# The last two routed experts of a gated feed-forward in plain float32 instead of split float32

## What was changed

Experts 6 and 7 (`PLAIN = NE - 2 = 6`) are computed with plain float32 operands. GpSimd splits only experts 1 to 5. The matmuls of experts 6 and 7 take their weights straight from `w_raw`. A plain float32 copy of the transposed normalised input, `xn2T`, is made once by ScalarE. The hidden values of the two experts go from `hid` into the down product as they are, without `hs`.

```
-        for e in range(EARLY, NE):
+        for e in range(EARLY, PLAIN):                     # GpSimd: split_expert
...
+        act.wait_ge(xn2_lo, 1)
+        act.activation(xn2T[:, :], T[:, 0, 0:SQ], ACT.Copy).then_inc(xn2_plain, 1)
...
+            if e < PLAIN:                                 # ScalarE: high part of hs
+                act.wait_ge(hid_done, 2 * e + 1)
...
         def hidden_lo(e, part):                           # VectorE: low part of hs
+            if e >= PLAIN:
+                return
...
         def hidden_tile(e, o, part, t):                   # TensorE
             for i, (s, m) in enumerate(PASSES):
+                if e >= PLAIN:
+                    if i == 0:
+                        last = pe.matmul(o[0:n, :], w_raw[:, e % RAW, part * HID + at:part * HID + at + n], xn2T[:, :], start=True, stop=True)
+                    continue
...
         def gate(e):
-            pe.wait_ge(we_lo, e + 1)
+            if e < PLAIN:
+                pe.wait_ge(we_lo, e + 1)
+            else:
+                pe.wait_ge(we_loaded[e % RAW], WLOADS * (e // RAW + 1))
+                pe.wait_ge(xn2_plain, 1)
...
         def up(e):
+            if e == 1:
+                pe.wait_ge(xn2_plain, 1)
...
         def down(e):
+            if e >= PLAIN:
+                for i, (at, n) in enumerate(HT):
+                    if i != 1:
+                        pe.wait_ge(hid_done, 2 * e + i // 2 + 1)
+                    last = pe.matmul(y_bank(e)[:, 0:SQ], w_raw[0:n, e % RAW, 2 * HID + i * D:2 * HID + (i + 1) * D], hid[0:n, k, i, :],
+                                     start=(i == 0), stop=(i == len(HT) - 1))
+                last.then_inc(down_mm, 1)
+                return
```

More of the change, by code:

```diff
@@ L59 @@
 EARLY = 3
+PLAIN = NE - 2
 RAW = 2
@@ L200, in build @@
     sb("mid_pad", [P, 6 * H * DH - (EARLY - 1) * 2 * WCOLS], F32, ffn_late)
-    w_late = sb("w_late", [P, NE - EARLY, 2, WCOLS], F32R, ffn_late)
+    w_late = sb("w_late", [P, PLAIN - EARLY, 2, WCOLS], F32R, ffn_late)
+    xn2T = sb("xn2T", [P, SQ], F32, ffn_late)
     yT = sb("yT", [P, 2, SQ], F32, ffn_late)
@@ L238, in build @@
     we_hi, we_lo = sem("we_hi"), sem("we_lo")
-    xn2_ps, xn2_hi, xn2_lo, logit_ps, route_step, sig_in, sig_exp = (
-        sem(n) for n in ("xn2_ps", "xn2_hi", "xn2_lo", "logit_ps", "route_step", "sig_in", "sig_exp"))
+    xn2_ps, xn2_hi, xn2_lo, xn2_plain, logit_ps, route_step, sig_in, sig_exp = (
+        sem(n) for n in ("xn2_ps", "xn2_hi", "xn2_lo", "xn2_plain", "logit_ps", "route_step", "sig_in", "sig_exp"))
     gu_mm, silu_done, hid_done, h_hi, h_lo, down_mm, y_done, stored = (
@@ L619, in _ @@
             act.activation(silu[0:n, k, 2, :], banks[2][0:n, 0:SQ], ACT.Silu).then_inc(silu_done, 1)
[L620 to L625, removed]
+            if e < PLAIN:
+                act.wait_ge(hid_done, 2 * e + 1)
+                if e >= 2:
+                    act.wait_ge(down_mm, e - 1)
+                act.activation(hs[:, k, 0, 0:2, :], hid[:, k, 0:2, :], ACT.Copy).then_inc(h_hi, 1)
+                act.wait_ge(hid_done, 2 * e + 2)
+                act.activation(hs[0:n, k, 0, 2, :], hid[0:n, k, 2, :], ACT.Copy).then_inc(h_hi, 1)
             if e >= 1:
@@ L1321, in down @@
         def down(e):
-            w, k = expert(e), e % 2
+            k = e % 2
             if e == 1:
@@ L1326, in down @@
                 pe.wait_ge(y_done, QT * (e - 1))
+            if e >= PLAIN:
[6 more added lines that the diff above has]
+                return
+            w = expert(e)
             parts = [(s, 0, i) for i, _ in enumerate(HT) for s in range(2)] + [(0, 1, i) for i in range(3)]
```

## The program it belongs to

```
x = x + tanh(g_xattn) * cross_attention(layernorm(x), ctx)     # 16 heads of 64
n = layernorm(x)
shared = (silu(n @ Wg) * (n @ Wu)) @ Wd                        # hidden size 352
probs  = sigmoid(n @ Wr * routing_bias)                        # 7 routed experts
top 2 of probs, divided by their sum -> weights (256, 7), zero elsewhere
routed = sum over e of expert_e(n) * weights[:, e]             # every expert on every row
x = x + tanh(g_ffn) * (shared + routed)
```

## The kernel as it stood

| what | value |
|---|---|
| time, median of 3 runs | 279.85 us (278.06 to 280.23) |
| span of the profiled execution, slowest core (core 1) | 278.9 us |
| spans of the eight cores | 272.2 to 278.9 us |
| TensorE busy | 260.2 us, 93% |
| VectorE busy | 217.1 us, 78% |
| ScalarE busy | 172.9 us, 62% |
| GpSimd busy | 113.7 us, 41% |
| TensorE share of the chain that ended last | 79% |

### Profiler output for the unedited kernel

The page is one execution under the profiler, slowest core; times in us unless marked ns, Lnnn a source line. Parts: engine busy times, 40 slices in busy tenths (PEclk is TensorE's granted clock), DMA queues, the critical chain, the costliest instruction groups (busy, mean ns, idle before and its releaser), DMA issues.

```text
span 278.9 us, 5247 instructions; the slowest of 8 cores (272.2 to 278.9 us)
## 1 busy us (share of the span) xinstructions
PE 260.2 (93%) x1835; PEld 239.1 (86%) x1835; DVE 217.1 (78%) x520; ACT 172.9 (62%) x364; POOL 113.7 (41%) x122
## 2 busy tenths in 40 slices
PE   5879999999999999999999999999999996985995
PEld 4678789999999999999999999999888894974994
DVE  2536998878887977878798878787788995699775
ACT  2315766767677776867767777777666761532562
POOL 4258971324150924233310506062606245995000
PEclk9968999999999999999999999999999999599799
DMA  4995000000230020000000000000110220220000
GB/s 127 169 213 84 0 2 4 0 2 0 71 86 0 4 78 2 1 2 0 0 2 1 2 0 2 0 4 0 46 35 0 80 78 0 80 78 0 4 0 20
DMA packets 11657, 8.91 MB, mean 32 GB/s; under 512 B 1566, under 2 KB 11120, under 8 KB 11632
## 3 DMA queue, kind: packets, MB, share of 16 engines
q1 hardware_dynamic: 11312, 8.44, 12.9%
q10 hardware_dynamic: 320, 0.14, 0.2%
HBM read 8.45 MB, written 0.13 MB: 31 GB/s over the span
## 4 chain that ended last, share of the span: by engine, by line
PE 79%; DVE 8%; DMA 4%; issue 3%; ACT 2%; POOL 2%; SPq 1%; DVEq 0%; POOLq 0%
PE S L1020 25%; PE PV L1165 16%; PE T L1142 15%; PE QO L1020 9%; PE S L1301 5%; DMA ctx_raw<-in_ctx 4%; PE QO L1175 2%; PE T L1301 2%; PE PV L1333 1%; DVE route L918 1%; DVE route L907 1%; DVE cmax L735 1%; DVE probsT L731 1%; POOL w_late L408 1%; PE QO L1333 1%
## 5 line engine op out<-in xcount | busy, mean ns | idle before, releaser
L1020 PE MATMUL S<-ctxT,qT 128*128 128x512 f32 (+2 forms) x384 | 90.7, 366 | 0.6 <-ACT probs L530 0.6
L735 DVE TENSOR_REDUCE cmax<-S 128x1 f32<-128x512 f32 (+2 forms) x128 | 70.2, 568 | 17.7 <-PE S L1020 16.0
L516 ACT ACTIVATE probsT<-T 128x512 fp32r<-128x512 f32 x94 | 56.3, 600 | 42.9 <-PE T L1142 42.8
L1020 PEld LDWEIGHTS S<-ctxT,qT 128*128 128x128 f32 x384 | 63.1, 194 | 7.2 <-ACT probs L530 0.8
L420 POOL TENSOR_TENSOR vs<-vstage,ones 128x512 fp32r<-128x512 f32 (+1 forms) x24 | 23.2, 968 | 101.3 <-ACT vstage L492 101.3
L1142 PE MATMUL T<-ident,probs 128*128 128x128 f32 (+1 forms) x406 | 63.1, 275 | 0.8 <-DVE probsT L731 0.5
L731 DVE TENSOR_TENSOR probsT<-T,probsT 128x512 fp32r<-128x512 f32 x94 | 62.3, 678 | 0.0
L530 ACT ACTIVATE probs<-S,shift 128x802 f32<-128x802 f32 x64 | 58.9, 927 | 0.3 <-DVE shift L749 0.3
L1165 PE MATMUL PV<-probsT,vs 128*128 128x256 f32 (+1 forms) x416 | 57.0, 284 | 0.3 <-ACT o_sb L535 0.2
L1142 PEld LDWEIGHTS T<-ident,probs 128*128 128x128 f32 (+1 forms) x406 | 48.6, 140 | 8.0 <-DVE probsT L731 0.9
L1165 PEld LDWEIGHTS PV<-probsT,vs 128*128 128x128 f32 (+1 forms) x416 | 51.4, 188 | 1.0 <-issue 0.8
(11 more groups left out here) (180 smaller groups left out, 325.5 us busy)
## 6 DMA issues: line engine op xcount, KB each, us to landing
w_raw<-in_L_ffn_routed_gate SPq DMA_DIRECT2D x7, 176.0 KB, 2.4
w_raw<-in_L_ffn_routed_up SPq DMA_DIRECT2D x7, 176.0 KB, 2.4
wo<-in_L_xattn_Wo SPq DMA_DIRECT2D x2, 512.0 KB, 11.5
w_raw<-in_L_ffn_routed_down SPq DMA_DIRECT2D x14, 64.0 KB, 2.2
ctx_raw<-in_ctx SPq DMA_DIRECT2D x3, 256.0 KB, 6.7
wq_raw<-in_L_xattn_Wq SPq DMA_DIRECT2D x1, 448.0 KB, 11.3
probs<-in_L_xattn_bk SPq DMA_DIRECT2D x1, 448.0 KB, 12.8
wk_raw<-in_L_xattn_Wk SPq DMA_DIRECT2D x1, 448.0 KB, 11.2
```

Of the source, the lines that this page charges most:

```text
L516: act.activation(probsT[:, n % 2, 0, kt:kt + 4, qt * P:(qt + 1) * P], bank.rearrange("p (m q) -> p m q", m=4), ACT.Copy).then_inc(signal, 1)
L735: dve.tensor_reduce(cmax[:, qt, c:c + 1], S[:, c, 0:CHUNKS[c][2]], AX.X, ALU.max).then_inc(chunk_max, 1)
L1020: last = pe.matmul(o, stationary(s), moving(m), start=start and i == 0, stop=stop and i == 2)
```

## Measured

The kernel now needs 2.4% less time.

The changed kernel takes 272.75 us in the median (272.02 to 273.53), beside 280.04 us for the kernel before in the same comparison: ratio 0.9762, 95% interval 0.9726 to 0.9799, that is 6.7 us less (5.6 to 7.7). 275.0 us was forecast, so the direction and the range held and the gain was about 2 us larger than the sum said. In the profiled execution of experiment 1, cores 4 and 5 were granted at most 0.81 of the clock from about 240 us on; they are left out of its means.

The account below looks back on a forecast made before the run. TensorE was taken as the bound, except early in the experts, where VectorE's routing, held by GpSimd's splits, stalls it. Terms -7.0 + 2.1 + 0.1 = -4.8 us on 279.85 gave 275.0 us, range 270.5 to 277.6.

Parts of the forecast that it names:

- The bound and the mechanism: Start of the experts: TensorE waits on VectorE's routing steps, stretched by GpSimd's splits of experts 6 and 7; 6.99 us lost.
- The stall term: Transposes (0) to (2), experts 1 and 2: without the splits, 6.78 us instead of 13.77, a gain of 6.99 us.
- TensorE runs without a wait until 248.6, so until there it is the bound: Expert start up to transpose(0): TensorE taken as the bound, so no gain counted there; nothing before 243.75 us changes.
- The plain price: TensorE, experts 6 and 7: plain matmuls cost 4.23 us per expert against 3.16 split, +2.1 us for both.
- about 4.5 us: Profile after: each of the two plain groups on TensorE takes about 4.5 us instead of 3.4.
- The bounds, 0.12 and 0.25: Limits in us for one plain 256-column matmul on TensorE: -2.0 to +2.7 us in all; 0.235 taken.
- rival A: TensorE, experts 6 and 7: a plain 256-column matmul costs only 0.12 us; 270.9 us, chance 0.12.
- 0.1 us of longer drain: End behind down(7): the last matmul's drain is 0.1 us longer, added to the sum.
- What is late next: VectorE after the change stays ahead of TensorE; thinnest cover 0.5 us, at `yT` of expert 1.
- Rival B: Half speed returns once (+1.5) or `yT` is late (+0.5), plain costs 0.25 (+0.6): 276.5 to 277.6 us, chance 0.15.
- Copies, `xn2T`, new waits at nothing: Dropped `hs` copies gain nothing; ScalarE's `xn2T` copy (about 0.4 us) and gate waits for loads stay hidden.
- The sum: Whole kernel: -7.0 + 2.1 + 0.1 = -4.8 us, giving a median of 275.0 us.

Follow-up runs that it names:

- experiment 1: The changed kernel, but GpSimd still splits the weights of experts 6 and 7, read by nobody: 280.88 us, ratio 1.0036 to the kernel before.
- experiment 5: The kernel before, with GpSimd's splits of experts 6 and 7 held back until expert 0's output is added: 280.53 us, ratio 1.0025.
- experiment 8: The changed kernel with expert 4's split right behind expert 3's, and expert 5's split behind the second normalisation: 269.64 us, ratio 0.9658 to the kernel before.
- experiment 4: The changed kernel, with each gate and up product of experts 6 and 7 done in two halves of 128 columns: 272.9 us, a single timed execution.
- experiment 3: The changed kernel, but ScalarE and VectorE still write the parts of `hs` for experts 6 and 7, unread: 272.70 us, ratio 0.9799 to the kernel before.
- experiment 9: The kernel of experiment 8 without GpSimd's wait for the second normalisation (`xn_ready` line removed): 272.35 us, ratio 0.9776 to the kernel before.
- experiment 7: The changed kernel, with GpSimd waiting for both halves of the second normalisation ahead of expert 4's split: 274.00 us, ratio 0.9795 to the kernel before.
- experiment 10: The kernel before, all experts split, with experiment 8's order and splits of 6 and 7 held until expert 1's output is added: 273.15 us, ratio 0.9767.
- experiment 11: As experiment 10, but expert 7 plain (`PLAIN = NE - 1`) and only expert 6's split held back: 269.95 us, ratio 0.9658 to the kernel before.

## Review

### Why the prediction held, and where it was off

*The bound and the mechanism*: held. The stretched routing steps were GpSimd's doing. The prediction argued it from two coinciding ends; experiments 1 and 5 show it, by putting splits back and by moving them onto steps that had been short. What in GpSimd's instruction holds VectorE's was not isolated. The Trainium skill's rule on the port that VectorE and GpSimd share (SBUF — State Buffer, "Who interferes with whom") fits every case above. The held instructions have two SBUF inputs (`leave_out`, `places`, `hidden_lo`) or are of the kind that may use both ports (`tensor_scalar`: the normalisation, 1.80 us beside a split and 0.35 without); the product into `hid`, with one operand in PSUM, keeps its 0.69 us beside one.

*The stall term*, -7.0 us: mis-sized, -7.9 measured (-4.25 - 3.63). The step that failed is "TensorE runs without a wait until 248.6, so until there it is the bound. [...] Nothing before 243.75 changes". That was read from core 1 alone. On five of the eight cores, transpose(0) came 15.6 to 16.0 us after the first expert matmul, not 11.4 as on core 1, since TensorE waited 2.5 to 4.3 us for the first `yT` (core 4 of the kernel before):

```profile
233.70 0.48 PE L1301 MATMUL S<-xnT,w_first 128*128 128x256 f32 x2 [0.56 <-ACT xnT L601]
...
249.36 0.69 PE L1340 MATMUL PV<-ident,yT 128*128 128x128 f32 x2 [4.32 <-ACT yT L610]
```

Transpose(0) to (2) is likewise core 1's: 13.77 us there, 10.40 in the mean. To transpose(2) the cores took 23.6 to 25.3 us, so the loss was of similar size on all, but lay in different places.

On core 1 itself 11.41 us went to transpose(0) with two half-speed stretches in them, and the prediction left them there. The one core that still has two after the change takes 11.24 us, those with one 9.7. Before, five cores had two such stretches at the start of the experts, after, one core. Why, stays open: the 1.6 us wait ahead of that place is the same in both kernels. These are counts of one execution of each kernel, and the other kernels with that wait had from none to three such cores. The clock isn't all of it either: cores 5 and 7 of the changed kernel have no half-speed stretch there and still take 9.77 and 9.75 us. On them a routing step meets the split of expert 5, which the change leaves in place, and TensorE waits for what follows (core 5):

```profile
239.57 1.77 DVE L898 TENSOR_SCALAR route<-route 128x14 f32<-128x14 f32 x1
...
242.32 0.79 PE L1360 MATMUL PV<-hs,w_first 128*128 128x256 f32 x3 [0.79 <-DVE hs L969]
```

In experiment 8 that split ends ahead of the same step (239.06 and 239.39 us on its slowest core) and no half speed is left there; 8.20 us on every core is the stretch without either loss.

*The plain price*, +2.1 us: mis-sized, +1.3 measured. I doubled the whole 0.117 us of a split matmul; measured are 0.216 us for 256 plain columns (experiment 4), which is 18 x 0.216 = 3.9 per expert against 3.16. That is +1.46 for two experts, and 1.30 are in the table. The rest, 0.16 us, is in down(7): in the chain of the kernel before its 9 matmuls took 1.24 us where those of down(6) took 1.07.

```profile
272.88 1.07 PE PV L1333 x9
273.95 1.24 PE S L1333 x9
```

Its last matmul there starts 0.07 us after the last low part of `hs` is written, so a short wait for `hs`, which a plain expert doesn't have, is the likely reason; no run isolates it. The 0.1 us of longer drain that the sum added did not come: the last matmul lasts 0.38 us after the change and lasted 0.37 before it.

The "about 4.5 us" for a group with plain gate and up products doesn't follow from the prediction's own prices. Both such groups hold a split down product of an earlier expert, so it should have said 12 x 0.235 + 9 x 0.117 + 0.22 = 4.1 us; 3.89 were measured.

The bounds, 0.12 and 0.25, held; rival A (0.12) is refuted. The Trainium skill's four passes for plain float32 (FP8 and Floating Point Precision, "TensorE Precision Notes") had pointed to 0.235 us. The trace nearly agrees: a product is two instructions 0.216 us apart, 0.43 us together, 3.7 times the 0.117 us of one split pass. The estimate from 4 to 3 passes was 4.2 us per expert, measured are 3.9, and the measurement decides.

*What is late next*: held. The thin cover of 0.5 us for `yT` of expert 1 was enough; between transposes (0) and (2) no core has a wait of TensorE over 0.25 us, and the half-speed stretch that every core had 12.6 to 20.9 us after its first expert matmul is gone on all. Rival B did not come.

*Copies, `xn2T`, new waits at nothing*: held but for what down(7) gained (experiment 3). The copy `xn2T` stands at 236.18 on core 6, in ScalarE's idle time, of which 1.12 us are still left before the exponential.

*The sum*: -4.8 forecast, -6.6 measured, from -0.9 in the first term, -0.8 in the second and -0.1 for the drain.

### What to carry to other kernels

When a small VectorE instruction varies tenfold in time, compare its end with GpSimd's; if they coincide, look for work to take from GpSimd or for an idle time to put it into, and then check what the moved work meets there, since of the moves tried here only one, into an idle time, gained beyond the change. Read the stall on all cores before summing it, not on the slowest one alone. Plain float32 in place of three float32r passes was 23% dearer on TensorE (3.9 for 3.16 us per expert), and still paid here, where the splitting stood in another engine's way.

### What was not expected

The same start-up wait of 1.6 us decides more than its length: with it, TensorE's granted clock fell to half at the start of the experts on 56 of 72 cores (nine traces), 1.5 us per stretch in experiment 9; with 0.15 us left of it (experiments 7, 8, 10 and 11) no core fell there, in 32 traces of a core. Experiments 8 and 9 differ in one line alone, which also moves a split, so that the shorter wait is what keeps the clock is likely and not isolated. And the largest step beyond the change, about 3 us (start and stage 37.0 for 40.3), came from two changed lines and no arithmetic.

The wait in the changed kernel, core 6 (experiment 8 shows the short one, 0.15 us, at 233.85):

```profile
234.62 0.65 PE L1287 MATMUL T<-ident,xn 128*128 128x128 f32 x2 [1.61 <-DVE xn L659]
```
